# A GRU by fixed-point sweeps, then experts: input parts and seeds from 16-bit passes on TensorE, z refills on ScalarE

### What does this kernel compute?

```python
Xz = einsum('btc,hc->tbh', X, Wxz) + bxz      # Xr, Xh alike
def step(H, xs):                              # scanned over t = 0..127
    Z = sigmoid(xz + H @ Whz.T + bhz)
    R = sigmoid(xr + H @ Whr.T + bhr)
    H_tilda = tanh(xh + R * H @ Whh.T + bhh)
    H_new = Z * H + (1.0 - Z) * H_tilda
    Y = H_new @ Whq.T + bhq
x = x + Ys
x = x + (shared expert + top 2 of 8 routed experts)(x) / 3
```

### What does the change do?

Sweep zero comes from f16 copies of x and of the input weights, made by VectorE, ScalarE and GpSimd. A seed of an f16 sweep is the f16 product of x and the weights, and a pass of two bias rows (fp32r) against ones, in place of the identity matmul. The exact inputs are made later, spread over the f16 sweeps: H by an fp32 matmul, which ScalarE rounds to `in_high`, from which an identity of -1 subtracts it, and which ScalarE reads again as `in_low`; R and Z by one fp32 matmul per row. In the fp32 sweeps ScalarE refills both gates. Seeds stand elsewhere in TensorE's order, a DMA of 2 bias rows is added, and 70 warm-up matmuls stand in place of 50 and 8.

```diff
-IN_ORDER = ((Z, 0), (H, 0), (R, 0), (H, 1), (Z, 1), (R, 1))
+FIRST_ORDER = ((Z, 0), (H, 0), (Z, 1), (H, 1))
...
-WARM_UP, WARM_FIRST, WARM_TURN = 50, 8, 10
+KEEP_HIGH = {B + CB + b: b for b in range(B)}
+KEEP_REST = {2 * B + CB * c: c for c in range(CHUNKS)}
+KEEP_LOW = {item + B: b for item, b in KEEP_HIGH.items()}
+KEEP_EXACT = {3 * B + CB * (gate * B + b): (gate, b) for gate in (R, Z) for b in range(B)}
+WARM_UP, WARM_TURN = 70, 10
...
+        x_round = sb("x_round", [P, N], F16)
+        w_in_round = sb("w_in_round", [P, GATES * P], F16)
+        bias_rows_sb = sb("bias_rows_sb", [2, GATES * P])
+        bias_round = sb("bias_round", [2, GATES * P], F32R)
+        ones_wide = sb("ones_wide", [2, CN])
+        ones_round = sb("ones_round", [2, CN], F32R)
...
-        in_high = sb("in_high", [P, GATES, N], F32R)
+        in_high = sb("in_high", [P, N], F32R)
...
-        in_ps = [[kept[gate][:, c * CN:(c + 1) * CN] if gate in kept else gate_bank[gate][c] for c in range(CHUNKS)] for gate in range(GATES)]
+        in_ps = {gate: [kept[gate][:, c * CN:(c + 1) * CN] for c in range(CHUNKS)] for gate in kept}
+        cand_in = [banks[6], banks[7]]
...
-            def seed(gate, c, full=False):
-                dst = gate_bank[gate][c]
-                add(dst, ident_round[:, :], tokens(in_high[:, gate, :], c), start=True)
-                if full:
-                    add(dst, ident_round[:, :], tokens(in_low, c))
+            def gate_cols(tensor, gate):
+                return tensor[:, gate * P:(gate + 1) * P]
+            def add_input(gate, c):
+                return add(gate_bank[gate][c], gate_cols(w_in_round, gate), tokens(x_round, c), start=True)
+            def add_bias(gate, c):
+                add(gate_bank[gate][c], gate_cols(bias_round, gate), ones_round[:, :])
+            def seed(gate, c):
+                add_input(gate, c)
+                add_bias(gate, c)
+            def seed_exact_cand(c):
+                add(gate_bank[H][c], ident_round[:, :], tokens(in_high, c), start=True)
+                add(gate_bank[H][c], ident_round[:, :], tokens(in_low, c))
...
-            keep_warm(banks[0], WARM_UP)
-            def project(gate, c):
-                pe.matmul(in_ps[gate][c], w_in_sb[:, gate * P:(gate + 1) * P], tokens(x_sb, c), start=True, stop=True).then_inc(in_done, 1)
-            pe.wait_ge(x_loaded[0], 16)
-            pe.wait_ge(w_in_loaded, 16)
-            project(Z, 0)
-            project(H, 0)
...
+            keep_warm(banks[6], WARM_UP)
+            pe.wait_ge(x_rounded, 1)
+            pe.wait_ge(w_in_zh_rounded, 1)
+            add_input(Z, 0).then_inc(first_done, 1)
+            add_input(H, 0).then_inc(first_done, 1)
+            pe.wait_ge(w_in_r_rounded, 1)
+            add_input(R, 0)
+            pe.wait_ge(x_rounded, 2)
+            add_input(Z, 1).then_inc(first_done, 1)
+            add_input(H, 1).then_inc(first_done, 1)
+            add_input(R, 1)
+            def first_biases(c):
+                pe.wait_ge(z_done, (c + 1) * CB)
+                add_bias(Z, c)
+                pe.wait_ge(cand_done, (c + 1) * CB)
+                add_bias(H, c)
+            def exact_cand_input(c):
+                pe.matmul(cand_in[c][:, 0:CN], gate_cols(w_in_sb, H), tokens(x_sb, c), start=True, stop=True).then_inc(cand_in_done, 1)
+            def subtract_high(c):
+                pe.wait_ge(cand_high, (c + 1) * CB)
+                if c == 0:
+                    pe.wait_ge(ident_rounded, 2)
+                add(cand_in[c][:, 0:CN], ident_minus[:, :], tokens(in_high, c)).then_inc(cand_rest, 1)
+            def exact_gate_input(gate, b):
+                if b == 0:
+                    pe.wait_ge(cand_low, CB if gate == R else B)
+                pe.matmul(row_tokens(kept[gate], b), gate_cols(w_in_sb, gate), row_tokens(x_sb, b), start=True, stop=True).then_inc(kept_done, 1)
...
+                pe.wait_ge(r_done if gate == R else z_done, swept(item) if gate == R else item + 1)
+                seed(gate, chunk_of(item))
+            def seed_cand(item, full):
+                if item + B >= ITEMS or next_full(item) != full:
+                    return
+                pe.wait_ge(cand_done, item + 1)
+                if full:
+                    pe.wait_ge(cand_low, (chunk_of(item) + 1) * CB)
+                    seed_exact_cand(chunk_of(item))
                 else:
-                    c = chunk_of(item)
-                    pe.wait_ge(r_high, c + 1)
-                    pe.wait_ge(z_high, c + 1)
-                seed(R, chunk_of(item))
-                seed(Z, chunk_of(item))
-            def seed_of_cand(item):
-                if item + B >= ITEMS:
-                    return
-                if item >= B:
-                    pe.wait_ge(cand_done, item + 1)
-                else:
-                    pe.wait_ge(h_high, chunk_of(item) + 1)
-                    pe.wait_ge(h_low, chunk_of(item) + 1)
-                seed(H, chunk_of(item), next_full(item))
+                    seed(H, chunk_of(item))
...
-            pe.wait_ge(rounded, 1)
-            seeds_of_gates(CB - 1)
-            keep_warm(banks[1], WARM_FIRST)
-            pe.wait_ge(rounded, 2)
+            pe.wait_ge(bias_rounded, 1)
+            add_bias(R, 0)
+            add_bias(R, 1)
+            exact_cand_input(0)
+            first_biases(0)
             for item in range(B, ITEMS + 1):
                 if item < ITEMS:
                     gate_of_item(R, item)
+                    if closes_chunk(item - 1) and item > B:
+                        seed_gate(R, item - 1)
+                    if closes_chunk(item - 2) and item > B + 1:
+                        seed_gate(Z, item - 2)
                     gate_of_item(Z, item)
-                if item == B:
-                    pe.wait_ge(r_high, 1)
-                    project(R, 1)
-                if closes_chunk(item - 2) and item - 2 >= CB:
-                    seeds_of_gates(item - 2)
-                if closes_chunk(item - 3):
-                    seed_of_cand(item - 3)
+                if closes_chunk(item - 3) and item > B + 2:
+                    seed_cand(item - 3, True)
                 if item > B:
                     cand_of_item(item - 1)
+                if closes_chunk(item - 2) and item > B + 2:
+                    seed_cand(item - 2, False)
+                if item == B + 1:
+                    first_biases(1)
+                    exact_cand_input(1)
+                if item in KEEP_REST:
+                    subtract_high(KEEP_REST[item])
+                if item in KEEP_EXACT:
+                    exact_gate_input(*KEEP_EXACT[item])
...
-            def round_r(c):
-                act.wait_ge(in_done, in_order(R, c))
-                act.activation(tokens(in_high[:, R, :], c), in_ps[R][c], ACT.Identity, bias=bias_of(R)).then_inc(r_high, 1)
-            def first_z(c):
-                act.wait_ge(in_done, in_order(Z, c))
-                act.activation(rows(z_gate, c, 1, SLOT), by_row(in_ps[Z][c]), ACT.Sigmoid, bias=bias_of(Z)).then_inc(z_done, CB)
-            def first_cand(c):
-                act.wait_ge(in_done, in_order(H, c))
-                act.activation(tokens(cand, c), in_ps[H][c], ACT.Tanh, bias=bias_of(H)).then_inc(cand_done, CB)
-            act.wait_ge(bias_ready, 1)
-            first_z(0)
-            first_cand(0)
-            round_r(0)
-            first_cand(1)
-            first_z(1)
+            def round_to(dst, src):
+                return act.activation(dst, src, ACT.Copy)
+            def first_z(c, b, count):
+                act.wait_ge(first_done, in_order(Z, c))
+                act.activation(z_gate[:, b:b + count, 1:SLOT], by_row(bank_of(Z, b, count)), ACT.Sigmoid, bias=bias_of(Z)).then_inc(z_done, count)
+            def first_cand(c, b, count):
+                act.wait_ge(first_done, in_order(H, c))
+                act.activation(row_tokens(cand, b, count), bank_of(H, b, count), ACT.Tanh, bias=bias_of(H)).then_inc(cand_done, count)
...
-            def refill_r(item):
+            def refill(gate, item):
                 if closes_chunk(item) and next_full(item):
-                    act.wait_ge(r_done, swept(item))
+                    act.wait_ge(r_done if gate == R else z_done, swept(item) if gate == R else item + 1)
+                    if item < FULL_ITEM:
+                        act.wait_ge(kept_done, (gate + 1) * B)
                     c = chunk_of(item)
-                    act.activation(gate_bank[R][c], in_ps[R][c], ACT.Identity, bias=bias_of(R)).then_inc(r_seeded, 1)
+                    act.activation(gate_bank[gate][c], in_ps[gate][c], ACT.Identity, bias=bias_of(gate)).then_inc(r_seeded if gate == R else z_seeded, 1)
+            def keep_cand(b, dst, low):
+                if low:
+                    act.wait_ge(cand_rest, b // CB + 1)
+                else:
+                    act.wait_ge(cand_in_done, b // CB + 1)
```

(126 more changed lines are left out.)

### What did one profiled run look like?

The page is one execution under the profiler, slowest core; times in us unless marked ns, Lnnn a source line. Parts: engine busy times, 40 slices in busy tenths (PEclk is TensorE's granted clock), DMA queues, the critical chain, the costliest instruction groups (busy, mean ns, idle before and its releaser), DMA issues.

```text
span 79.5 us, 1714 instructions; the slowest of 8 cores (76.5 to 79.5 us)
## 1 busy us (share of the span) xinstructions
PE 71.5 (90%) x488; PEld 60.6 (76%) x488; DVE 62.3 (78%) x254; ACT 52.7 (66%) x203; POOL 5.8 (7%) x12
## 2 busy tenths in 40 slices
PE   6869954899999999899999999999989999999950
PEld 6757833677887676699999999999977898766820
DVE  0015889887888899999999999999996369988620
ACT  0706563977777799999999999999950288170000
POOL 1004001000000000000000000000000991000000
PEclk9999999955555999999999999999999999999999
DMA  0950850000000000000000000000000000000022
GB/s 2 239 124 16 277 219 0 0 8 8 0 0 0 0 0 0 0 8 0 4 0 0 0 0 8 0 4 0 0 0 4 0 8 0 0 0 0 0 70 74
DMA packets 1343, 2.14 MB, mean 27 GB/s; under 512 B 412, under 2 KB 1204, under 8 KB 1332
## 3 DMA queue, kind: packets, MB, share of 16 engines
q1 hardware_dynamic: 900, 1.74, 6.9%
q10 hardware_dynamic: 432, 0.27, 1.3%
HBM read 1.74 MB, written 0.26 MB: 25 GB/s over the span
## 4 chain that ended last, share of the span: by engine, by line
PE 75%; DVE 10%; DMA 5%; issue 4%; ACT 2%; DVEq 0%
PE bank L283 49%; PE bank L397 9%; PE bank L310 6%; DMA w_in_sb<-w_in 5%; PE bank L454 5%; PE bank L448 3%; DVE reset_round L634 3%; DVE update L638 2%; DVE state_round L642 2%; PE bank L441 1%; PE bank L413 1%; ACT cand L556 1%; DVE in_low L809 1%; DVE x L647 1%; DVE out_sb L752 1%
## 5 line engine op out<-in xcount | busy, mean ns | idle before, releaser
L283 PE MATMUL bank<-in_high,ident_round 128*128 128x256 f32 x56 | 20.0, 402 | 2.0 <-DVE in_low L809 1.0
L283 PE MATMUL bank<-state_full,w_rec_sb 128*128 128x128 f32 x112 | 20.2, 303 | 0.2 <-DVE state_full L642 0.2
L556 ACT ACTIVATE cand<-bank 128x128 f32<-128x128 f32 x56 | 15.6, 279 | 6.0 <-PE bank L283 5.1
L638 DVE SCALAR_TENSOR_TENSOR update<-z_gate,cand 128x128 f32<-128x128 f32 x60 | 16.7, 279 | 2.5 <-ACT cand L556 1.3
L283 PEld LDWEIGHTS bank<-state_full,w_rec_sb 128*128 128x128 f32 x112 | 15.6, 189 | 1.1 <-ACT bank L564 0.3
L553 ACT ACTIVATE z_gate<-bank 128x128 f32<-128x128 f32 x56 | 15.7, 280 | 0.6
L283 PEld LDWEIGHTS bank<-in_high,ident_round 128*128 128x128 f32 x56 | 11.8, 234 | 2.5 <-DVE in_high L807 1.2
L642 DVE TENSOR_TENSOR_SCAN state_round<-z_gate,update 128x129 f16<-128x129 f32 x28 | 11.9, 424 | 0.1
L642 DVE TENSOR_TENSOR_SCAN state_full<-z_gate,update 128x129 f32<-128x129 f32 x28 | 11.8, 421 | 0.0
L283 PE MATMUL bank<-reset_full,w_rec_sb 128*128 128x128 f32 x56 | 10.9, 276 | 0.4 <-ACT cand L556 0.4
L283 PE MATMUL bank<-state_round,w_rec_round 128*128 128x128 f16 x56 | 9.8, 254 | 0.2
(11 more groups left out here) (82 smaller groups left out, 78.3 us busy)
## 6 DMA issues: line engine op xcount, KB each, us to landing
moe_w<-w_moe SPq DMA_DIRECT2D x1, 968.0 KB
x_sb<-x_t SPq DMA_DIRECT2D x2, 128.0 KB, 3.6
out_t<-out_sb SPq DMA_DIRECT2D x2, 128.0 KB, 2.7
w_in_sb<-w_in ACTq DMA_DIRECT2D x1, 192.0 KB, 3.8
w_rec_sb<-w_rec SPq DMA_DIRECT2D x1, 192.0 KB, 4.1
small_sb<-small ACTq DMA_DIRECT2D x1, 37.5 KB, 3.9
ident_bf<-identity ACTq DMA_DIRECT2D x1, 32.0 KB, 4.3
sel_sb<-selectors SPq DMA_DIRECT2D x1, 24.0 KB
```

The lines of the kernel that those rows point to most:

```text
L283: return pe.matmul(dst, lhs, rhs, start=start, stop=stop, skip_group_check=True)
L556: return act.activation(row_tokens(cand, b, count), bank_of(H, b, count), ACT.Tanh)
L638: return dve.scalar_tensor_tensor(out=update[:, b:b + count, 1:SLOT], in0=z_gate[:, b:b + count, 1:SLOT], scalar=1.0, in1=by_row(row_token ...
```

### How long did it take before?

| | us |
|---|---|
| median of 3 runs | 81.44 (81.33 to 81.82) |
| profiled execution, its time / span of its slowest core | 81.31 / 79.5 (core 4) |
| spans of the eight cores | 76.5 to 79.5 |
| PE busy, of the span | 71.5 (90%) |
| DVE busy | 62.3 (78%) |
| ACT busy | 52.7 (66%) |
| POOL busy | 5.8 (7%) |

### Did it help?

Slower: a run takes 30.4% more time than it did.

The kernel after takes 106.16 us, the median of 4 runs (105.41 to 106.22), against 81.38 us before: a ratio of 1.304 (95% interval 1.291 to 1.317). It is slower by 24.8 us. All eight cores take longer, with spans of 99.6 to 103.6 us in the profiled execution (76.5 to 79.5 before).

A forecast was written before the change was run, and what follows sets the result against it. The prediction took chains of stages as the bound: the start, then VectorE item after item in f16 and fp32 sweeps. 81.44 - 4.0 - 1.0 + 0.3 + 1.3 = 78.0, rounded down to 77.8 us, range 75.3 to 80.2.

The forecast's parts named there:

- At full clock I expect 0.3 us lost: f16 sweeps: each seed becomes two passes and each chunk gains an exact fp32 pass; TensorE's slack leaves 0.3 us lost.
- at 1 to 2 us on the slowest core: f16 sweeps at half clock, TensorE busy throughout: doubled seeds stretch the chunk, costing 1 to 2 us on the slowest core.
- strongest way to end slower: f16 sweeps all at half clock, chunk 1.35 to about 2.2 us, fp32 sweeps gain nothing: near 86 us; slower 0.05.
- 4 us saved: Start: input splitting leaves VectorE's queue; item 0 weighed near 6.2 us, item 4 near 9.2 instead of 13.07.
- 0.09 us a chunk, about 1 us over twelve chunks: fp32 sweeps: z's refill leaves VectorE, ScalarE becomes the limit at 1.74 us a chunk instead of 1.83.

### Why was the prediction wrong?

**The outcome.** Forecast were 77.8 us (75.3 to 80.2) and faster; measured were 106.16 us, 24.8 us slower than 81.38. The cause is the bias pass of each f16 seed, whose operands have 2 rows between passes of 128 rows. With the same passes over 128 rows, padded by zeros, the kernel took 76.94 us, 29.2 us less. The kernel before with nothing but such 2-row passes added took 109.58 us.

**How the 29.2 us are made up.** In the profiled executions core 4 took 103.5 us with the change and 74.8 us with the bias passes over 128 rows. Of the 28.7 us between them 27.4 lie in the f16 sweeps, which took 48.8 us (9.54 to 58.36) against 21.4. There are two parts, and with 128 rows neither is there. First, TensorE doesn't overlap such a pass with its neighbours. Each seed starts with the f16 product of x and the weights (the x pass), and the bias pass follows; from the start of the x pass to the weight load behind the bias pass goes 0.52 us, where 128 rows take 0.23, both at full clock. The Trainium skill, in TensorEngine Tiling (Array Packing), section Key Properties, has a rule that fits: "Changing tiling mode (not just tile) drains the TensorE". If a pass of 2 or 64 rows counts as another mode than one of 128 rows, which no trace here names, each seed drains the array twice by that rule. The traces agree with it: there is 0.15 us of idle ahead of the bias pass's load, and 64 rows take the 0.51 us that 2 rows take. With 64 rows the f16 sweeps took 30.1 us on a core at full clock: 8.7 us more than with 128 rows. Second, TensorE's granted clock fell from 2.4 to 1.2 GHz between 7.8 and 10.8 us, core by core, and stayed down until it came back between 55 and 60 us, when the fp32 sweeps had begun. In one execution of the 64-row kernel one core ran so, and its f16 sweeps took 48.3 us, beside 30.1 of a neighbour with the same program: 18.1 us. The two parts are 26.8 of the 27.4 us.

**The step "At full clock I expect 0.3 us lost", for seeds of two passes.** This step failed. The count of the passes was right, and a second pass of 128 rows is nearly free: on cores at full clock the f16 sweeps took 20.65 us without any bias pass and 21.44 with the passes over 128 rows. I priced the bias pass like a pass of the seed before, which has 128 rows, and took no note that its operands have 2. Such a pass costs 0.29 us more of TensorE than one of 128 rows at full clock, and there are 42: 8.7 us at the end of the f16 sweeps with 64 rows, where I wrote 0.3. The old kernel had no pass of that shape in its sweeps, so no row could price it, and that should have widened the range.

**The step that priced the half clock "at 1 to 2 us on the slowest core".** This step failed by about ten times: it came to 18 us. I read 7.7 us of half clock on one core as the measure of what would come. After the change the page shows it for 49 us, and all eight cores were as slow. My strongest way to end slower named this, half clock for all f16 sweeps, but gave a chunk (half of a sweep, with three seeds) 2.2 us and the kernel 86 us, for it had only the doubled passes in it; its own numbers, 81.44 - 4.0 + 14 x 0.85, would have given 89. Measured were 3.5 us a chunk on average (48.8 us over fourteen). At half clock the stretch from the x pass to what follows the bias pass is 0.86 us with 2 rows and 0.43 us with 128, three times a chunk.

**The start, "4 us saved".** The mechanism was right and the size near. On core 4 item 4, the first of the f16 sweeps, was weighed at 9.54 us instead of 13.07, 3.5 us earlier, and with 128 rows at 9.06, 4.0 us earlier. I had written 9.2. Item 0 came at 6.24 and 5.93 instead of the 6.2 I had written.

**The fp32 sweeps, "0.09 us a chunk, about 1 us over twelve chunks".** The direction was right and the size too large: a chunk went from 1.83 to 1.79 us, and the whole stretch from item 32 to the last item from 25.3 us to 25.0 with 128 rows, 0.3 us instead of 1. VectorE now waits 0.17 us a chunk for ScalarE, as the step said. The prediction took 0.17 us from one of ScalarE's activations to the next, which none of its rows shows; they started 0.15 to 0.23 us apart, and that makes the 1.79 us out of its 1.74.

**The sum without the failed terms.** With the bias passes over 128 rows core 4 took 74.8 us against 79.5 before. The start gave 4.0 us, the f16 sweeps 1.0 (22.4 to 21.4), the fp32 sweeps 0.3, and the experts and the store took 0.6 more. The 1.0 us is the sum of two things. The kernel before lost 1.7 us to half clock on this core: its f16 sweeps took 22.4 us, and 20.7 on the two cores whose clock held. The new seeds and the exact inputs cost 0.7 us at full clock (20.7 to 21.4), where I wrote 0.3. So the 76.94 us of that kernel lie near my 77.8 partly by luck: I had counted on a gain of 1 us in the fp32 sweeps that wasn't there, and on a loss to the half clock where there was a gain.

**What stays open.** Why the clock falls with these passes, and why it stays down, isn't settled. With 64 rows it fell early on one core of eight, with 14 passes of 2 rows on none, with 28 on four of eight cores in one execution, by their spans, and on seven in two others, and with 42 every core was slow. Half clock itself isn't new. In the kernel before it came on six of eight cores and without any bias pass on three, and there it went away within the f16 sweeps, after some 3 to 10 us. With the short passes a core that had fallen early stayed down until the fp32 sweeps had begun. The Trainium skill, in TensorE: Matmul & The Clock Gate, section Part 1, says that "the default state is throttled, and activity releases the throttle". By that rule the idle time in and around the passes would be what keeps the clock down, and the order of the runs fits. But a core at 0.50 shows TensorE busy for 10.00 of 10.00 us, so the profile's busy share doesn't tell. Neither does it ahead of the fall: from 7 to 9 us core 4 shows 1.41 us of busy time with the change, where the clock fell, and 1.36 us with 128 rows, where it held. Whether filled rows count beyond the lost overlap can't be said: 64 rows and 2 rows have the same times, and only one execution with 64 rows was made.

### What carries over to other kernels?

Look at the rows of every matmul (the partitions it contracts over), not only at its columns: a bias pass of 2 or of 64 rows in a stream of 128-row passes cost TensorE 0.29 us more at full clock than a 128-row pass, and padding it with zero rows brought 29 us of 106 back. Where TensorE already fell to half clock on some cores before a change, added passes without overlap can bring it down on all of them for the whole stage, so read the clock of every core before pricing TensorE's slack. A price read from a row holds only for an instruction of that shape.

### What did the runs show of the hardware?

- Cores with the same program differed in their clock: with 64 rows the spans were 83.0 to 84.6 us on seven cores and 101.9 us on the eighth. After the change the clock fell between 7.8 and 10.8 us and didn't recover until 55 to 60 us, in the fp32 sweeps, although TensorE was the limit all the time. In the kernel before, cores that fell came back after some 3 to 10 us.
- A pass of few rows between passes of 128 rows costs by the change, and not by the number of its rows: 0.51 to 0.52 us with 2 rows and with 64 rows, 0.23 us with 128, from the pass ahead to what follows, at full clock. At half clock it was 0.86 us with 2 rows and 0.43 with 128, on one core.
- The recorded clock can be wrong for a core: in one execution of the kernel after, core 3 has a mean of 1.000 and a span of 104.2 us, no shorter than the 99.4 to 103.0 us of the cores at 0.75 to 0.78. With two bias passes in three over 2 rows, core 7 of the execution of 101.24 us has 0.997 and a span of 99.4 us, and from the x pass over a 2-row pass to the next matmul it took 0.86 us, the time of the cores at half clock. The span and the times of the passes are the surer sign.
